# Routed mixture of experts: the block product leaves PSUM through ScalarE, and the expert gate moves to the last pass

## Chip, cores and metric

One core of one Trainium2 chip. The metric is the device time of one execution in microseconds (us), the median of several runs. Engines are named as in the profile: PE (TensorE), PEld (its weight loads), DVE (VectorE), ACT (ScalarE), POOL (GpSimd), SP (SyncE).

## What is computed

A transformer layer with adaptive layer norms: linear attention, then a mixture of experts. Two batches b of 1024 tokens, 512 features; in tiles of 128 tokens that is tiles 0 to 7 (batch 0) and 8 to 15 (batch 1). The part that the change touches:

```python
mod = (_silu(c) @ wmod).reshape(2, 6, 1, -1)      # six rows for each batch
sb, cb, gb = mod[:, 3], mod[:, 4], mod[:, 5]
gb = (2 * (gb >= 0) - 1) * jnp.maximum(jnp.abs(gb), 0.25)
...
h = _layernorm(x, axis=-1) * (1 + cb) + sb
# in the experts: top 2 of 8 by softmax, their weights normalised to sum 1
for e in range(8):
    out = out + combine[:, e, None] * (h @ Wa[e] @ Wb[e])
x = x + gb * out
```

`gb` (the expert gate) is a row of 512 numbers for each batch; `combine` is one number for each token and expert.

## The kernel before

Every product is done in fp32r with split operands (hi and lo parts, three products for one). The engines run programs of their own, in an order written out by hand, and meet at semaphores. TG = TB = 8 tiles a batch; NT = 16.

**Two ways through the experts.** Batch 0 is routed: `scatter_rows` writes for each chosen pair of token and expert a row of metadata into a table in HBM (where its result goes, which token, its weight). From it come 23 blocks (BLOCKS) of 128 rows, each of one expert. Batch 1 is dense: all eight experts for each tile (`experts_up`, `scale_up`, `transpose_s`, `experts_down`, `gate_ffn`, `add_ffn`).

**The block pipeline.** The 23 blocks are laid as slots into the dense steps 10 to 13 by the table SLOTS: two in step 10 (place d), seven in each of the other three, one in place a and pairs in b, c, d (step 13 ends with 21 and 22). The dense step i of PE (`dense_step`, L1820) runs experts_up(i), slots a, attention(i+1), slots b, the first half of experts_down(i-1) with slots c in its midst, its second half (L1765), slots d, transpose_h (L1497) and transpose_s (L1799). In slot s:
- PE: transposes block s+1 (L1673), multiplies block s by its Wa (`block_up`, L1682), and block s-1 by its Wb (`block_down`, L1695 to L1698) into one PSUM bank, y_ps. The latter waits until y of block s-2 has left the bank (y_ready).
- ACT: copy_xT(s+1) (L842), copy_up(s) (L847, the hi part), copy_wa(s+2) (L857, which first loads the expert number into a register, L856).
- DVE: rest_of_up(s) (L1250, the lo part), then gate_y(s-1) (L1257): takes y out of PSUM times the row's weight (meta_blk column 2) times the gate row (mods GB of batch 0) into one of three buffers y_blk.
- POOL: gather_block(s+3) (L614) and scatter_block(s-1) (L622), an indirect DMA that writes the rows of y_blk to `parts` in HBM.
- SP: the metadata of later blocks (L447).

**The end of a step.** ACT runs `split_hT` (L710) and `split_sT` (L837) behind its last slot. DVE runs `rest_of_hT` (L1030), `normalise_q` (L1133 to L1143, makes qz), `rest_of_s` (L1330), then in the next step `rest_of_qz`, `top2` (L1289 to L1314) and `scale_up` (L1321). PE goes on with experts_up of the next step, whose first half needs hT_hi alone; before the router's products (L1738) it waits for hT_lo, and behind them it transposes qz (L1627).

**The last pass.** When all scatters have landed (step 14 on SP), `load_parts` fetches for each tile of batch 0 the two halves (best and second expert) into part[n][0] and part[n][1]. `finish(n)` on DVE (L1270, L1272) adds both to x. Its places come from the table FINISH: finish 0 and 1 in step 14 ahead of slots c and gate_ffn (L1346); finish 2 in step 15 ahead of top2, 3 to 5 behind scale_up and ahead of gate_ffn; 6 and 7 behind the last rest_of_s, ahead of the last tile's ffn and add (L1462, L1464). SP stores each tile as it is ready. The last products of PE (L1896 to L1901, tile 15) wait for ffn_ready of tile 14, since they take the same bank.

Of the kernel before, what the change touches and what calls it, by code (L numbers as in the profile page):

```python
# [20 lines left out]
ALU = mybir.AluOpType  # L21
ACT = mybir.ActivationFunctionType
# [13 lines left out]
CA, SA, SB, CB, GA, GB = range(6)  # L36
# [4 lines left out]
def adaln_block(nc, x, c_cols, wq, wk, wv, wo, router, wa, wb, wmod, out):  # L41
# [32 lines left out]
    def at(name, shape, dt, offset):  # L74
        return nc.alloc_sbuf_tensor_at(name, shape, dt, offset=offset)
# [11 lines left out]
    BLOCKS = 2 * TG + E - 1  # L87
    PAIRS = 2 * TG * P
    TABLE_ROWS = (E + 1) * CAP
    XBLK, WBLK, YBLK, MBLK = 4, 3, 3, 5  # L90
# [3 lines left out]
    meta_blk = at("meta_blk", [P, BLOCKS, META], F32, BLOCK_AT + (XBLK + WBLK) * ROW)  # L94
# [5 lines left out]
    xq = at("xq", [P, NT, C], F32, XQ_AT)  # L100
# [19 lines left out]
    mods = at("mods", [P, 6, B, C], F32, MODS_AT)  # L120

    def stage(name, n, dt=F32, rows=1, shape=None):
        return at(name, shape or [P, rows * C], dt, STAGE_AT + n * ROW)
# [20 lines left out]
    y_blk = [stage("y_blk0", 5), stage("y_blk1", 6), stage("y_blk2", 9)]  # L144
# [10 lines left out]
    def row_at(name, offset):  # L155
        return at(name, [P, C], F32, offset)
# [4 lines left out]
    part = [[row_at(f"part{t}_{half}", part_at[2 * t + half]) for half in range(2)] for t in range(TG)]  # L161
# [81 lines left out]
    with ExitStack() as ctx:  # L243
# [12 lines left out]
        xT_ps, y_ps, up_ps = banks[6], banks[7], misc_ps[:, 272:272 + P]  # L256
        logit_ps, pos_ps, total_ps = misc_ps[:, 400:400 + E], misc_ps[:, 416:416 + E], misc_ps[:, 432:432 + E]

        def sem(name):
            return ctx.enter_context(nc.semaphore(name))  # L260
# [54 lines left out]
        blk_out = [sem(f"blk_out{n}") for n in range(YBLK)]  # L315
# [3 lines left out]
        y_mm, y_ready = sem("y_mm"), sem("y_ready")  # L319
# [6 lines left out]
        all_up_mm, s_ready, s_transposed = sem("all_up_mm"), sem("s_ready"), sem("s_transposed")  # L326
        sT_hi_ready, sT_lo_ready = sem("sT_hi_ready"), sem("sT_lo_ready")
        ffn_mm, ffn_ready, ffn_added, last_out_ready = (sem(s) for s in ("ffn_mm", "ffn_ready", "ffn_added", "last_out_ready"))
        half_added = sem("half_added")
        out_ready = sem("out_ready")  # L330

        pool_passed, dve_passed, act_passed = (sem(s) for s in ("pool_passed", "dve_passed", "act_passed"))
# [1 line left out]
        def wait(eng, s, value):  # L334

            if not (isinstance(value, int) and value <= 0):
                eng.wait_ge(s, value)
# [8 lines left out]
        def cols(j, width=P):  # L346
            return slice(j * width, (j + 1) * width)
# [15 lines left out]
        LAST_STEP = max(SLOTS)  # L363
# [22 lines left out]
        def dense(n):  # L386
            return NT + n - TG
# [303 lines left out]
        def _(act):  # L691
# [13 lines left out]
            def split_hT(m, last_read=None):  # L705
                act.wait_ge(h_transposed, m + 1)
                if last_read is not None:
                    act.wait_ge(*last_read)
                for g in range(2):
                    nc.scalar.activation(hT_hi[:, cols(g, C // 2)], hT_ps[:, cols(g, C // 2)], ACT.Copy).then_inc(hT_hi_ready, 1)  # L710
# [82 lines left out]
            def split_qz(n):  # L793
                act.wait_ge(qz_transposed, n + 1)
                wait(act, attn_mm, n)
                nc.scalar.activation(qzT_hi[:], t_ps[region(n)][:], ACT.Copy).then_inc(qzT_hi_ready, 1)
# [15 lines left out]
            def square_sum(n):  # L812
                act.wait_ge(h_ready, dense(n) + 1)
                wait(act, norm_ready, n)
                nc.scalar.activation(square[:], h[:], ACT.Square, accum_out=sq_sum[:]).then_inc(sq_ready, 1)

            def exp_gap(n):
                if n < TG:
                    act.wait_ge(gap_ready, n + 1)
                else:  # L820
                    act.wait_ge(combine_step, TOP2 * (n - TG) + 4)
                nc.scalar.activation(ratio[:], gap[:], ACT.Exp).then_inc(ratio_ready, 1)

            def copy_logits_T(n):
                act.wait_ge(logit_T_mm, n - TG + 1)
                nc.scalar.activation(logits_T[:], misc_ps[0:2 * E, 0:P], ACT.Copy).then_inc(logits_T_ready, 1)
# [7 lines left out]
            def split_sT(n):  # L834
                for j in range(NB):
                    act.wait_ge(s_transposed, NB * (n - TG) + j + 1)
                    nc.scalar.activation(sT_hi[:, j * EPB:(j + 1) * EPB, :], sT_ps[j][:], ACT.Copy).then_inc(sT_hi_ready, 1)  # L837

            def copy_xT(s):
                act.wait_ge(xT_mm, s + 1)  # L840
                wait(act, up_mm, s - 1)
                nc.scalar.activation(xT_blk[s % 2][:], xT_ps[:], ACT.Copy).then_inc(xT_ready, 1)  # L842

            def copy_up(s):
                act.wait_ge(up_mm, s + 1)
                wait(act, y_mm, s - 1)
                nc.scalar.activation(upT_hi[:, s % 2, :], up_ps, ACT.Copy).then_inc(up_hi_ready, 1)  # L847

            def copy_wa(s):

                if s >= WBLK:
                    act.wait_ge(up_mm, s - WBLK + 1)
                if s == 0:
                    act.wait_ge(tables_ready, 1)
                    act.wait_ge(wa_in, 32)
                e = act.value_load(blk_expert[0:1, s:s + 1], min_val=0, max_val=E - 1)  # L856
                nc.scalar.activation(wa_blk[:, s % WBLK, :].rearrange("p (k r) -> p k r", r=R),  # L857
                                     wa_f[:, :, bass.ds(e * R, R)], ACT.Copy).then_inc(wa_copied, 1)

            def block_slot(s):  # L860

                if s == 0:
                    copy_wa(0)
                    copy_wa(1)
                    copy_xT(0)
                if s + 1 < BLOCKS:
                    copy_xT(s + 1)
                copy_up(s)
                if s + 2 < BLOCKS:
                    copy_wa(s + 2)  # L870

# [17 lines left out]
            def dense_step(i):  # L889
                a, b, c, d = SLOTS.get(i, NO_SLOTS)  # L890
                copy_logits_T(i)
                if i + 1 < NT:
                    split_qz(i + 1)
                exp_gap(i)
                for s in a:
                    block_slot(s)
                for s in b:
                    block_slot(s)
                if i + 1 < NT:
                    square_sum(i + 1)  # L900
                for s in c + d:
                    block_slot(s)
                if i + 1 < NT:
                    split_hT(dense(i + 1))
                split_sT(i)

            copy_v(TB)
# [36 lines left out]
        def _(dve):  # L944
# [304 lines left out]
                wait(dve, y_mm, s - 1)  # L1249
                nc.vector.tensor_tensor(upT_lo[:, s % 2, :], up_ps, f32(upT_hi[:, s % 2, :]), ALU.subtract).then_inc(up_ready, 1)  # L1250

            def gate_y(s):

                dve.wait_ge(y_mm, s + 1)
                if s >= YBLK:
                    dve.wait_ge(blk_out[s % YBLK], 16 * (s // YBLK))
                nc.vector.scalar_tensor_tensor(out=y_blk[s % YBLK][:], in0=y_ps[:],  # L1257
                                               scalar=meta_blk[:, s, 2:3], in1=mods[:, GB, 0, :],
                                               op0=ALU.mult, op1=ALU.mult).then_inc(y_ready, 1)

            def block_slot(s):

                rest_of_up(s)
                if s >= 1:
                    gate_y(s - 1)

            def finish(n):

                dve.wait_ge(part_in[n // 2], 64)
                nc.vector.tensor_tensor(xq[:, n, :], xq[:, n, :], part[n][0][:], ALU.add).then_inc(half_added, 1)  # L1270
                dve.wait_ge(half_added, n + 1)
                nc.vector.tensor_tensor(xq[:, n, :], xq[:, n, :], part[n][1][:], ALU.add).then_inc(out_ready, 1)  # L1272

            def norm_2(n, between=()):

# [95 lines left out]
            def dense_step(i):  # L1371
                a, b, c, d = SLOTS.get(i, NO_SLOTS)
                if i + 1 < NT:
                    rest_of_qz(i + 1)
                if i == TG + 2:
                    make_tables()
                for n in FINISH.get(i, NO_SLOTS)[0]:
                    finish(n)
                top2(i)
                scale_up(i)  # L1380
                for s in a:
                    block_slot(s)
                if i + 1 < NT:
                    add_attention(i + 1)
                    norm_2(i + 1, [lambda s=s: block_slot(s) for s in b])
                for n in FINISH.get(i, NO_SLOTS)[1]:
                    finish(n)
                for s in c:
                    block_slot(s)
                gate_ffn(i - 1)  # L1390
                if i == TG + 2:
                    floor_gate_row(3, GB, 0)
                for s in d:
                    block_slot(s)
                if i + 1 < NT:
                    rest_of_hT(dense(i + 1))
                if i == LAST_STEP:
                    gate_y(BLOCKS - 1)
                if i + 2 < NT:
                    normalise_q(i + 2)  # L1400
                rest_of_s(i)
# [536 lines left out]
```

## Time and profile before

| | |
|---|---|
| median of 3 runs | 436.25 us (435.78 to 436.43) |
| profiled execution, its own time | 436.27 us |
| its span | 434.4 us |
| mean granted clock of PE | 0.996 of full speed |
| GpSimd busy, share of the span | 185.8 us, 43% |
| data moved | 47.60 MB, mean 110 GB/s |

The span is the time from the first to the last record of the execution; times in rows count from its start. Busy times of PE come from modelled ends, so two matmuls in a row overlap in their rows; the pitch between starts is what counts. In a row of the timeline "[0.64 <-DVE qz L1143]" means that the engine sat idle for 0.64 us before it, and that DVE's instruction of line 1143, which wrote qz, ended that. A row with x4 stands for four instructions in a row, with their joint length. An instruction that follows the one before it without such a bracket was not seen to wait.

### The profile page before, as it was taken

The numbers are of one execution on the slowest core, as the hardware profiler recorded it, in microseconds if no ns is written. First come the engines' busy times: TensorE is split into PE (matmuls) and PEld (weight loads), VectorE is DVE, ScalarE is ACT, GpSimd is POOL, SyncE is SP. The second block draws the span as 40 slices with busy tenths as digits, with TensorE's granted clock in tenths as the row PEclk, the third lists the DMA queues.
The fourth block names the chain that finished last, engine by engine and source line by source line (L and its number), as shares of the span: only waits on it lengthen the run. The fifth ranks groups of instructions, "written<-read, shape, count | busy, mean of one in ns | idle before, by whom it ended". The sixth has DMA issues, their size and how long they took to land.

```text
span 434.4 us, 6883 instructions
## 1 busy us (share of the span) xinstructions
PE 406.6 (94%) x2131; PEld 326.1 (75%) x2131; DVE 340.6 (78%) x738; ACT 161.5 (37%) x338; POOL 185.8 (43%) x225
## 2 busy tenths in 40 slices
PE   5999999899999999999998898979999999999996
PEld 2578777787778888888766676767887887877876
DVE  6778878878598999999999988887637637637796
ACT  1836555334323432332343251134443443442101
POOL 0044443433554654674660423172374374462211
PEclk9999999999999999999999899999999999999999
DMA  7999200000131032211222930035145145142934
GB/s 275 387 388 394 105 0 0 0 2 0 33 129 48 26 48 27 34 42 24 50 45 49 372 42 5 24 75 147 42 154 150 49 151 171 28 137 78 365 139 146
DMA packets 26225, 47.60 MB, mean 110 GB/s; under 512 B 6541, under 2 KB 6925, under 8 KB 26192
## 3 DMA queue, kind: packets, MB, share of 16 engines
q1 hardware_dynamic: 20848, 34.82, 25.4%
q0 software_dynamic: 4192, 10.26, 8.1%
q10 hardware_dynamic: 1152, 2.10, 1.3%
q8 instruction: 17, 0.28, 0.3%
q14 instruction: 16, 0.13, 0.1%
HBM read 36.51 MB, written 12.50 MB: 113 GB/s over the span
## 4 chain that ended last, share of the span: by engine, by line
PE 44%; DVE 28%; issue 11%; ACT 7%; POOL 5%; DMA 4%; ACTq 0%; SPq 0%; POOLq 0%; DVEq 0%
PE bank L1512 13%; PE bank L1682 4%; PE bank L1750 3%; DMA x_blk<-h_rows,meta_blk 3%; PE bank L1723 3%; PE bank L1724 2%; DVE bn L1006 2%; DVE den L1135 2%; ACT hT_hi L710 2%; DVE h L1025 2%; DVE q_ksum L1133 2%; PE bank L1673 2%; DVE xq L1154 2%; PE bank L1759 2%; PE bank L1760 2%
## 5 line engine op out<-in xcount | busy, mean ns | idle before, releaser
L1512 PE MATMUL bank<-w_hi,hT_hi 128*128 128x512 f32 x192 | 56.4, 415 | 0.0
L1512 PE MATMUL bank<-w_lo,hT_hi 128*128 128x512 f32 x192 | 51.8, 391 | 0.1
L1512 PE MATMUL bank<-w_hi,hT_lo 128*128 128x512 f32 x192 | 51.7, 391 | 0.0
L524 POOL TENSOR_SCALAR var_eps<-mean_var 128x1 f32<-128x1 f32 x24 | 14.9, 619 | 80.8 <-DVE mean_var L1009 80.2
L1512 PEld LDWEIGHTS bank<-w_lo,hT_hi 128*128 128x128 f32 x192 | 36.0, 188 | 8.6 <-DVE w_lo L1034 0.5
L1512 PEld LDWEIGHTS bank<-w_hi,hT_lo 128*128 128x128 f32 x192 | 36.0, 188 | 8.2 <-DVE hT_lo L1030 0.3
L622 POOL DMA_INDIRECT parts<-y_blk,meta_blk x23 | 23.8, 1035 | 40.5 <-DVE y_blk L1257 36.8
L1512 PEld LDWEIGHTS bank<-w_hi,hT_hi 128*128 128x128 f32 x192 | 33.4, 189 | 6.1 <-issue 1.4
L545 POOL TENSOR_TENSOR k_acc<-k_acc,k_sb 128x512 f32<-128x512 f32 x14 | 24.3, 1738 | 24.0 <-DVE k_sb L1060 24.0
L1025 DVE SCALAR_TENSOR_TENSOR h<-h,rstd,mods 128x512 f32<-128x512 f32 x24 | 24.6, 1023 | 9.8 <-POOL rstd L526 9.4
L614 POOL DMA_INDIRECT x_blk<-h_rows,meta_blk x23 | 23.8, 1033 | 15.0 <-DMA meta_blk<-slots 9.5
L710 ACT ACTIVATE hT_hi<-bank 128x256 fp32r<-128x256 f32 x48 | 15.6, 377 | 34.9 <-PE bank L1512 26.1
L1723 PE MATMUL bank<-wa_hi,hT_hi 128*128 128x512 f32 x64 | 27.9, 436 | 0.0
L1250 DVE TENSOR_TENSOR upT_lo<-bank,upT_hi 128x128 fp32r<-128x128 f32 x23 | 6.7, 292 | 25.6 <-ACT upT_hi L847 25.4
L1030 DVE TENSOR_TENSOR hT_lo<-bank,hT_hi 128x512 fp32r<-128x512 f32 x24 | 16.5, 687 | 12.1 <-ACT hT_hi L710 12.0
L1724 PE MATMUL bank<-wa_lo,hT_hi 128*128 128x512 f32 x64 | 25.6, 401 | 0.0
L1682 PE MATMUL bank<-xT_blk,wa_blk 128*128 128x128 f32 x184 | 24.5, 276 | 0.4 <-DVE upT_lo L1250 0.3
L1682 PEld LDWEIGHTS bank<-xT_blk,wa_blk 128*128 128x128 f32 x184 | 22.3, 192 | 1.0 <-issue 1.0
L603 POOL DMA_INDIRECT slots<-meta,slot x16 | 19.4, 1216 | 7.6 <-issue 4.0
L842 ACT ACTIVATE xT_blk<-bank 128x512 f32<-128x512 f32 x23 | 13.6, 592 | 24.4 <-PE bank L1673 24.4
L725 ACT ACTIVATE exp_k<-bank 128x512 f32<-128x512 f32 x16 | 9.6, 598 | 31.8 <-PE bank L1512 29.5
L987 DVE SCALAR_TENSOR_TENSOR mod_acc<-wmod_raw,silu_c,mod_acc 128x512 f32<-128x512 f32 x30 | 20.7, 746 | 0.4
(225 smaller groups left out, 1004.6 us busy)
## 6 DMA issues: line engine op xcount, KB each, us to landing
xq<-x SPq DMA_DIRECT2D x18, 256.0 KB, 4.1
wmod_raw<-wmod SPq DMA_DIRECT2D x4, 1024.0 KB, 15.0
part<-parts SPq DMA_DIRECT2D x16, 256.0 KB, 5.4
out<-xq SPq DMA_DIRECT2D x15, 256.0 KB, 2.6
wmod_raw<-wmod SPq DMA_DIRECT2D x4, 512.0 KB, 5.3
wo_f<-wo SPq DMA_DIRECT2D x2, 1024.0 KB, 11.0
wa_raw<-wa SPq DMA_DIRECT2D x1, 2048.0 KB, 17.0
xq<-x SPq DMA_DIRECT2D x1, 2048.0 KB, 19.6
```

What stands on the lines that cost most here:

```text
L545: nc.gpsimd.tensor_tensor(k_acc[:], k_acc[:], k_sb[:], ALU.add).then_inc(k_added, 1)
L603: nc.gpsimd.indirect_dma_start(out=slots[:, :], out_offset=bass.IndirectOffsetOnAxis(ap=slot[:, n % ROWS, k:k + 1], axis=0), in_=meta[:, n ...
L614: nc.gpsimd.indirect_dma_start(out=x_blk[:, s % XBLK, :], out_offset=None, in_=h_rows[:, :], in_offset=bass.IndirectOffsetOnAxis(ap=meta_b ...
L622: nc.gpsimd.indirect_dma_start(out=parts[:, :], out_offset=bass.IndirectOffsetOnAxis(ap=meta_blk[:, s, 0:1].bitcast(U32), axis=0), in_=y_b ...
L710: nc.scalar.activation(hT_hi[:, cols(g, C // 2)], hT_ps[:, cols(g, C // 2)], ACT.Copy).then_inc(hT_hi_ready, 1)
L987: last = nc.vector.scalar_tensor_tensor(out=acc[:], in0=wmod_raw[:, n, k, :], scalar=silu_c[:, k, b:b + 1], in1=acc[:], op0=ALU.mult, op1= ...
L1025: nc.vector.scalar_tensor_tensor(out=h[:], in0=h[:], scalar=rstd[:, 0:1], in1=shift, op0=ALU.mult, op1=ALU.add).then_inc(h_ready, 1)
L1030: nc.vector.tensor_tensor(hT_lo[:], hT_ps[:], f32(hT_hi[:]), ALU.subtract).then_inc(hT_lo_ready, 1)
L1512: last = mm(dst, part[:, cols(k)], w_of(k), start=(part is hi and w_of is w_hi_of and k == 0), stop=(part is passes[2][0] and w_of is pass ...
L1682: last = mm(up_ps, wa_blk[:, s % WBLK, cols(k)], xT_blk[s % 2][:, cols(k)], start=(k == 0), stop=(k == KC - 1))
L1723: mm(all_up_ps[j][:], hT_hi[:, cols(k)], wa_hi[:, k, cols(j, C)], start=(k == 0), stop=False)
L1724: mm(all_up_ps[j][:], hT_hi[:, cols(k)], wa_lo[:, k, cols(j, C)], start=False, stop=False)
```

## The change

ACT takes y of a block out of PSUM, scaled by the row's weight alone (`copy_y`), at a new place in its queue: behind copy_up(s) and ahead of copy_wa(s+2). For the last block it stands behind split_hT and ahead of split_sT. The waits are those of gate_y. DVE's gate_y goes. The gate row is applied in `finish`: the two halves are added to each other, multiplied by the gate row and added to x, three operations instead of two, each waiting for the one before.

```diff
+            def copy_y(s):
+
+                act.wait_ge(y_mm, s + 1)
+                if s >= YBLK:
+                    act.wait_ge(blk_out[s % YBLK], 16 * (s // YBLK))
+                nc.scalar.activation(y_blk[s % YBLK][:], y_ps[:], ACT.Copy, scale=meta_blk[:, s, 2:3]).then_inc(y_ready, 1)
+
...
                 copy_up(s)
+                if s >= 1:
+                    copy_y(s - 1)
                 if s + 2 < BLOCKS:
                     copy_wa(s + 2)
...
                     split_hT(dense(i + 1))
+                if i == LAST_STEP:
+                    copy_y(BLOCKS - 1)
                 split_sT(i)
...
-            def gate_y(s):
-
-                dve.wait_ge(y_mm, s + 1)
-                if s >= YBLK:
-                    dve.wait_ge(blk_out[s % YBLK], 16 * (s // YBLK))
-                nc.vector.scalar_tensor_tensor(out=y_blk[s % YBLK][:], in0=y_ps[:],
-                                               scalar=meta_blk[:, s, 2:3], in1=mods[:, GB, 0, :],
-                                               op0=ALU.mult, op1=ALU.mult).then_inc(y_ready, 1)
-
             def block_slot(s):
 
                 rest_of_up(s)
-                if s >= 1:
-                    gate_y(s - 1)
 
             def finish(n):
 
                 dve.wait_ge(part_in[n // 2], 64)
-                nc.vector.tensor_tensor(xq[:, n, :], xq[:, n, :], part[n][0][:], ALU.add).then_inc(half_added, 1)
+                both, other = part[n][0], part[n][1]
+                nc.vector.tensor_tensor(both[:], both[:], other[:], ALU.add).then_inc(half_added, 1)
                 dve.wait_ge(half_added, n + 1)
-                nc.vector.tensor_tensor(xq[:, n, :], xq[:, n, :], part[n][1][:], ALU.add).then_inc(out_ready, 1)
+                nc.vector.tensor_tensor(both[:], both[:], mods[:, GB, 0, :], ALU.mult).then_inc(part_gated, 1)
+                dve.wait_ge(part_gated, n + 1)
+                nc.vector.tensor_tensor(xq[:, n, :], xq[:, n, :], both[:], ALU.add).then_inc(out_ready, 1)
...
-                if i == LAST_STEP:
-                    gate_y(BLOCKS - 1)
                 if i + 2 < NT:
                     normalise_q(i + 2)
```

## Rows read from the trace of the kernel before

**Rows 1.** Page, part 1: busy us (share of the span), instructions.

```profile
PE 406.6 (94%) x2131; PEld 326.1 (75%) x2131; DVE 340.6 (78%) x738; ACT 161.5 (37%) x338; POOL 185.8 (43%) x225
```

**Rows 2.** Groups by line and form: busy us, mean ns, idle before.

```profile
L1257 DVE SCALAR_TENSOR_TENSOR y_blk<-bank,meta_blk,mods 128x512 f32<-128x512 f32 x23 | 17.3, 751 | 2.1 <-PE bank L1698 0.2
...
L796 ACT ACTIVATE qzT_hi<-bank 128x512 fp32r<-128x512 f32 x16 | 9.6, 597 | 27.8 <-PE bank L1627 27.8
...
L748 ACT ACTIVATE mod_acc<-wmod_raw,silu_c 128x512 f32 x6 | 4.1, 738 | 0.0
```

**Rows 3.** Windows: length, busy us (and count) by engine, granted clock, DMA.

```profile
310.00:330.00 20.00, 19.73 (x126) 16.64 (x125) 10.44 (x20) 11.05 (x24) 14.15 (x17) 1.00 0.41 131
410.00:420.00 10.00, 10.00 (x57) 8.13 (x56) 9.21 (x25) 2.50 (x8) 2.73 (x3) 1.00 0.62 233
```

**Rows 4.** Timeline of TensorE: start, us, operation, [idle before it <-releaser].

```profile
300.08 0.65 PE L1627 MATMUL bank<-ident,qz 128*128 128x128 f32 x4 [0.64 <-DVE qz L1143]
...
332.32 0.66 PE L1627 MATMUL bank<-ident,qz 128*128 128x128 f32 x4 [0.64 <-DVE qz L1143]
```

**Rows 5.** Timeline of ScalarE, end of step 11.

```profile
327.19 0.28 ACT L847 ACTIVATE upT_hi<-bank 128x128 fp32r<-128x128 f32 x1 [0.30 <-PE bank L1682]
327.82 0.63 ACT L857 ACTIVATE wa_blk<-wa_f 128x512 f32 x1 [0.35 <-issue]
328.36 0.64 ACT L710 ACTIVATE hT_hi<-bank 128x256 fp32r<-128x256 f32 x2
```

**Rows 6.** Timeline of VectorE, end of step 11.

```profile
327.89 0.75 DVE L1257 SCALAR_TENSOR_TENSOR y_blk<-bank,meta_blk,mods 128x512 f32<-128x512 f32 x1
329.04 0.69 DVE L1030 TENSOR_TENSOR hT_lo<-bank,hT_hi 128x512 fp32r<-128x512 f32 x1 [0.39 <-ACT hT_hi L710]
```

**Rows 7.** Timeline of TensorE, between two pairs of slots in step 11.

```profile
321.26 2.05 PE L1765 MATMUL bank<-wb_hi,sT_lo 128*128 128x512 f32 x8
```

**Rows 8.** Timeline of VectorE, steps 14 and 15.

```profile
409.55 0.68 DVE L1270 TENSOR_TENSOR xq<-xq,part 128x512 f32<-128x512 f32 x1
410.26 0.69 DVE L1272 TENSOR_TENSOR xq<-xq,part 128x512 f32<-128x512 f32 x1
410.87 0.69 DVE L1270 TENSOR_TENSOR xq<-xq,part 128x512 f32<-128x512 f32 x1
...
412.80 0.68 DVE L1030 TENSOR_TENSOR hT_lo<-bank,hT_hi 128x512 fp32r<-128x512 f32 x1
...
418.84 1.29 DVE L1321 TENSOR_TENSOR s_sb<-bank,combine 128x512 f32<-128x512 f32 x2 [0.22 <-PE bank L1750]
...
424.23 0.69 DVE L1346 TENSOR_TENSOR ffn<-bank,mods 128x512 f32<-128x512 f32 x1
425.29 1.29 DVE L1330 TENSOR_TENSOR sT_lo<-bank,sT_hi 128x512 fp32r<-128x512 f32 x2 [0.38 <-ACT sT_hi L837]
...
431.88 0.42 DVE L1464 TENSOR_TENSOR xq<-xq,ffn 128x256 f32<-128x256 f32 x1
```

**Rows 9.** Timeline of TensorE, steps 14 and 15.

```profile
414.02 0.22 PE L1738 MATMUL bank<-hT_hi,router 128*16 128x128 f32 x1
...
416.31 0.39 PE L1723 MATMUL bank<-wa_hi,hT_hi 128*128 128x512 f32 x1
...
425.40 0.36 PE L1896 MATMUL bank<-wb_hi,sT_hi 128*128 128x256 f32 x1 [0.34 <-ACT sT_hi L837]
```

**Rows 10.** TensorE around two waits: timeline rows, then windows as in rows 3.

```profile
245.28 0.27 PE L1738 MATMUL bank<-hT_hi,router 128*16 128x128 f32 x1 [1.44 <-DVE logits L1172]
...
248.98 0.40 PE L1723 MATMUL bank<-wa_hi,hT_hi 128*128 128x512 f32 x1
...
291.41 0.63 PE L1673 MATMUL bank<-ident,x_blk 128*128 128x128 f32 x4 [2.43 <-ACT xT_blk L842]
...
246.00:247.00 1.00, 1.00 (x5) 0.86 (x4) 0.93 (x4) 0.27 (x1) 0.92 (x2) 0.50 1.04 430
...
291.00:292.00 1.00, 0.59 (x6) 0.62 (x7) 1.00 (x1) 0.26 (x1) 0.91 (x1) 1.00 0.14 49
```

More of the change, by code:

```diff
@@ L328, in adaln_block @@
         ffn_mm, ffn_ready, ffn_added, last_out_ready = (sem(s) for s in ("ffn_mm", "ffn_ready", "ffn_added", "last_out_ready"))
-        half_added = sem("half_added")
+        half_added, part_gated = sem("half_added"), sem("part_gated")
         out_ready = sem("out_ready")
```

## The prediction

> **What bounds the kernel now.** I read the page first. TensorE is busy for 94% of the span, VectorE (DVE) for 78%, ScalarE (ACT) for 37% [rows 1]. That average invites the guess that moving 23 products of 0.75 us, 17.3 us in all [rows 2], from DVE to ACT must pay. It has to be read by stage. The change touches two stages. In the routed stage (steps 10 to 13) one step takes 32.24 us (from one transpose of qz at 300.08 to the next at 332.32 [rows 4]), and TensorE is busy for 19.73 of 20 us in the stretch 310 to 330, DVE for 10.44 and ACT for 11.05 [rows 3]: DVE isn't the limit there. In the last stage it nearly is: 9.21 of 10 us in 410 to 420 [rows 3].
>
> So I looked next at the few places where TensorE waits in the routed stage. At the end of each of steps 10, 11 and 12 it waits about 0.64 us for DVE's qz; two of the three stand in [rows 4]. Step 11 shows why. ACT copies up (327.19), waits for the expert number of the next weights and copies them (327.82), and only then splits hT (328.36) [rows 5]. DVE has finished y_blk at 328.64 and waits 0.39 us for that split; then come hT_lo at 329.04 [rows 6] and, back to back, the steps of normalise_q that end in qz and release the transpose at 332.32 [rows 4]. The link that sets the step is ACT's queue, not the y product on DVE.
>
> **The change, part by part.**
>
> *Removed from DVE in the routed stage:* 23 times 0.75 us. Worth nothing at the step ends, since hT_lo waited for ACT anyway [rows 6]; inside a step TensorE is the cover. At the two places in step 13 where TensorE itself waits briefly for a y (before L1695 of the last block, and before the second half of L1799) ACT does the same work at the same moment. ACT's plain copy of this size out of PSUM takes 0.60 us, a scaled one out of SBUF 0.74 [rows 2], against 0.75 on DVE: a gain of 0 to 0.3 us over both, taken as 0.
>
> *Added to ACT's queue:* copy_y(s-1) stands between copy_up(s) and copy_wa(s+2). It waits for y_mm, the end of the block's second product, which on TensorE comes after the first one. ACT started copy_up at 327.19, DVE started y_blk at 327.89 [rows 5, 6], so copy_y starts 0.70 us later than copy_up. What is queued behind it now starts from there: the expert number and wa_blk came 0.63 us after copy_up's start [rows 5] and will come 0.63 us after copy_y's, as long as copy_y itself passes its place on within that time (0.60 to 0.74 long, with some overlap, so it does). Hence wa_blk, hT_hi, hT_lo and qz are each 0.70 us late, and TensorE already waits for qz: plus 0.70 us in each of steps 10, 11, 12, which are built alike [rows 4]. That is **2.1 us**. Step 13 has no copy_wa in its last two slots and waits for no qz: 0. Bounds: 0 if something gives the delay back (nothing in rows 4 to 6 does), 0.75 a step if copy_y's length shows in full, so 0 to 2.3 us.
>
> Inside a pair of slots, the second copy_xT and copy_up come some 0.4 us later than now, but what they write is wanted only in the next slot, and the least that TensorE has between two pairs is the eight products of L1765, 2.05 us [rows 7]. Taken as 0; as a bound, 0.4 for each of the about 10 pairs, 4 us. POOL's scatter waits for y_ready, which comes at the same moment as before; the meta_blk read only changes engine. 0.
>
> *Added to DVE in the last pass:* one product more for each of 8 tiles. The pitch from one add to the next that depends on it is 0.71 us (409.55 to 410.26), and to the independent one 0.61 (to 410.87) [rows 8]. So a finish goes from 1.32 to 2.03 us, plus 0.71. Where it lies:
> - finish 0 and 1 stand ahead of hT_lo (412.80, 0.68 long) [rows 8]. It ends at 413.48 + 1.42 = 414.90, and TensorE wants it for the router at 414.02 [rows 9]: it stalls 0.9 us.
> - finish 2 stands ahead of top2, so scale_up moves from 418.84 by 3 x 0.71, less the 0.22 us that it waited for TensorE [rows 8]: 420.75. That ends near 422.0, and transpose_s wants it only some 3 us later.
> - finish 3, 4 and 5 stand ahead of gate_ffn (424.23, which waited some 0.2 us for TensorE) [rows 8]: 424.23 + 1.91 + 2.13 - 0.2 = 428.07. It ends at 428.76. TensorE's last products wait for that (ffn_ready), since the bank is the same: they start at 428.8 instead of 425.40 [rows 9], **3.4 us** later. The stall of 0.9 lies inside this; TensorE, which was through with transpose_s at 425.40 - 0.34 = 425.06 [rows 9], then sits idle from 425.96 to 428.8, about 2.85 us.
> - finish 6 and 7 then run beside the last products. The two subtractions of rest_of_s (1.29 us long, a pitch of 1.2 [rows 8]) come first, so DVE is through with the finishes at 428.07 + 0.61 + 1.2 + 4.06 = 433.95 and with the first half of the last tile at 434.8, just when TensorE ends (6.0 us after its start: now 425.40 [rows 9], and DVE's last ffn right in front of the last add at 431.88 [rows 8]). So 3.4 us stays at the end; the last add moves from 431.88 [rows 8] to 435.3, and the 2.1 us from its end to the end of the span stay as they are.
> Bounds for the last stage: below, 0 (if the finishes found idle time on DVE; 9.21 of 10 us busy speaks against it); above, 5.7, all eight pitches.
>
> *TensorE's clock after that idle time.* The granted clock stood at its lower level (1.2 GHz) at 246 to 247 us, behind a wait of 1.44 us that followed very small matmuls; it stayed at 2.4 GHz behind a wait of 2.43 us, in the stretch 291 to 292 [rows 10]. The same sequence, from the router's first matmul to the third large one behind the small transpose, took 3.70 us at 245.28 and 2.29 at 414.02 [rows 9, 10]: a fall costs 1.4 us. Mine is longer than either wait, so neither row is the nearer: ends 0 and 1.4, and the middle is taken, 0.7. The Trainium skill (TensorE: Matmul & The Clock Gate, "Part 1: The HAM clock gate") says that recent activity alone grants the full clock and that an idle stretch takes it back; by that rule the fall happens, and the sum would be 0.7 higher (first rival).
>
> **The sum:** 2.1 + 3.4 + 0.7 = 6.2 us. The profiled execution took 436.27 us (span 434.4 and 1.87 around it), 0.02 from the median of 436.25; so 442.5 us. Without the clock's fall 441.8, with it 443.2.
>
> **Rivals.**
> - *All as above, and the clock falls in full*, ahead of the last products: 443.2. For: my 2.85 us is the longest wait in the stages read. Against: 2.43 us did nothing [rows 10]. *Or it doesn't fall*: 441.8. These are the two ends of the forecast; 0.40 and 0.29.
> - *Only the last pass costs.* ACT is busy for 11.05 of 20 us [rows 3] and takes the copy in its stride; a step end stays as it is. 436.3 + 3.4 + 0.7 = 440.4. Against: 0.39 us of DVE waiting for ACT [rows 6]. Chance 0.10.
> - *Only the steps cost.* The third operation in a finish hides, as part of it may be waiting for the parts' transfers anyway: 438.4. Against: no finish waits for one now [rows 8]. Chance 0.06.
> - *ACT becomes the bound in the slots.* Each of the about 10 pairs then passes the 0.4 us by which its second copies are late on to TensorE, half of it or all: 2 to 4 us more, about 445. Against: the other products between pairs. Chance 0.10.
> - *Faster.* If ACT had hT_hi ready before DVE ends y_blk, hT_lo would start up to 1.2 us earlier and TensorE's 0.65 us waits for qz would go: minus 1.9, with the two y waits minus 2.2. It decides in the last slot of steps 10 to 12, at the point where hT_hi ends before 328.6; and the last pass must then cost under 2.2. 434.1 to 436. Against: ACT's queue order, which the change makes longer. Chance 0.03. No change within 0.2%: a mixture of the same, 0.02.
> - *It doesn't do what it says* (the scaled copy slower than any row, over 1 us): falls under ACT as the bound.
>
> **How the numbers follow.** The forecast has 0.69, both ends of the clock's price in it. From the cases: faster 0.03, within 0.2% (0.9 us, about what a measurement of this kernel can tell from no change) 0.02, slower 0.95. The range reaches from under the case of the last pass alone, 439.8, to near ACT as the bound, 444.6; it leaves out the 438.4, the faster cases and half of that bound.
>
> **What would show it.** Right: in steps 10 to 12 the wait before the transpose of qz about 1.3 us instead of 0.65; DVE's hT_lo waiting some 1.8 us for ACT's hT_hi; hT_hi following wa_blk without a gap; DVE about 12 us less busy in all (23 x 0.75 less 8 x 0.7); in the last stage a stall of 0.9 before the router's matmuls and one of about 2.9 us before L1896, ended by DVE's ffn. Wrong: an unchanged wait for qz, waits for ACT inside the slots, or a last stage that isn't longer by about 3.4 us.

## The result and the profile after

The changed kernel took 442.69 us in the median of four runs (441.73 to 443.31), against 436.34 for the kernel before: a ratio of 1.0146 (95% interval 1.0133 to 1.016). It is slower by 6.35 us. Its profiled execution took 442.38 us, span 440.6, which is 6.2 us over the span of before.

The page of the changed kernel, part 1, answers to [rows 1]:

```profile
PE 408.6 (93%) x2131; PEld 327.5 (74%) x2131; DVE 328.7 (75%) x723; ACT 174.7 (40%) x361; POOL 185.8 (42%) x225
```

DVE is busy for 328.7 us where it was 340.6, ACT for 174.7 where it was 161.5. The transfer of work happened as announced, and the time went up all the same.

The groups by line and form of the changed kernel, ACT (busy us, mean ns, idle before), answer to [rows 2]:

```profile
L854 ACT ACTIVATE y_blk<-bank,meta_blk 128x512 f32<-128x512 f32 x23 | 15.8, 688 | 8.2 <-PE bank L1699 7.7
...
L864 ACT ACTIVATE wa_blk<-wa_f 128x512 f32 x23 | 14.5, 631 | 1.0 <-issue 1.0
```

The same group of the kernel before:

```profile
L857 ACT ACTIVATE wa_blk<-wa_f 128x512 f32 x23 | 14.5, 632 | 7.7 <-issue 7.7
```

The scaled copy out of PSUM takes 0.688 us. The weights' copy (L864) hardly waits for its expert number any more: 1.0 us of idle time ahead of it in all; before it was 7.7.

**Step ends.** TensorE in the timeline of the changed kernel (start, us, operation, idle before), for step 10 and the end of step 11; it answers to [rows 4]:

```profile
295.47 0.60 PE L1498 MATMUL bank<-ident,h 128*128 128x128 f32 x4
...
297.26 0.50 PE L1724 MATMUL bank<-wa_hi,hT_hi 128*128 128x512 f32 x1 [0.19 <-ACT hT_hi L710]
...
300.80 0.66 PE L1628 MATMUL bank<-ident,qz 128*128 128x128 f32 x4 [0.95 <-DVE qz L1154]
...
333.79 0.66 PE L1628 MATMUL bank<-ident,qz 128*128 128x128 f32 x4 [0.94 <-DVE qz L1154]
```

From the transpose of h to that of qz it is 5.33 us (295.47 to 300.80). Before it was 4.64 (295.44 to 300.08). The first product of before stood in its trace at

```profile
296.86 0.47 PE L1723 MATMUL bank<-wa_hi,hT_hi 128*128 128x512 f32 x1
```

So it came 1.42 us behind the transpose of h, and comes 1.79 behind it now: 0.37 us of the delay lie there, of which 0.19 shows as a new wait for ACT's hT_hi. The other 0.32 lie ahead of the transpose of qz, where the wait is 0.95 instead of 0.64. ACT at the end of step 11 of the changed kernel, which answers to [rows 5]:

```profile
328.07 0.27 ACT L847 ACTIVATE upT_hi<-bank 128x128 fp32r<-128x128 f32 x1
328.67 0.69 ACT L854 ACTIVATE y_blk<-bank,meta_blk 128x512 f32<-128x512 f32 x1 [0.33 <-PE bank L1699]
329.30 0.63 ACT L864 ACTIVATE wa_blk<-wa_f 128x512 f32 x1
329.83 0.64 ACT L710 ACTIVATE hT_hi<-bank 128x256 fp32r<-128x256 f32 x2
```

copy_up, then a wait for the product, copy_y, 0.63 us later the weights, 0.53 later hT_hi. And DVE of the same stretch, which answers to [rows 6]:

```profile
330.50 0.69 DVE L1041 TENSOR_TENSOR hT_lo<-bank,hT_hi 128x512 fp32r<-128x512 f32 x1 [1.84 <-ACT hT_hi L710]
```

DVE, rid of y_blk, waits 1.84 us for ACT where it waited 0.39. The waits of TensorE between 290 and 412 us in the changed kernel (us in total, times, longest):

```profile
PE bank L1628 <- DVE qz L1154: 2.8, 3, 1.0
...
PE bank L1724 <- ACT hT_hi L710: 0.6, 3, 0.2
PE bank L1674 <- DMA x_blk<-h_rows,meta_blk: 0.5, 2, 0.2
PE bank L1696 <- ACT y_blk L854: 0.4, 1, 0.4
PE bank L1800 <- ACT y_blk L854: 0.3, 1, 0.3
```

The wait for the rows of x_blk that POOL gathers was 0.97 us in the execution of before (0.27, 0.34 and 0.36). It is shorter here. The two waits for y_blk were there before too, for DVE (0.48 and 0.41 us, now 0.41 and 0.34).

**Last stage.** DVE of the changed kernel, to set beside [rows 8]:

```profile
410.91 0.68 DVE L1271 TENSOR_TENSOR part<-part,part 128x512 f32<-128x512 f32 x1
...
412.96 0.68 DVE L1271 TENSOR_TENSOR part<-part,part 128x512 f32<-128x512 f32 x1
...
415.62 0.68 DVE L1041 TENSOR_TENSOR hT_lo<-bank,hT_hi 128x512 fp32r<-128x512 f32 x1
...
429.56 0.68 DVE L1349 TENSOR_TENSOR ffn<-bank,mods 128x512 f32<-128x512 f32 x1
...
437.61 0.42 DVE L1463 TENSOR_TENSOR ffn<-bank,mods 128x256 f32<-128x256 f32 x1 [1.16 <-PE bank L1902]
438.07 0.43 DVE L1465 TENSOR_TENSOR xq<-xq,ffn 128x256 f32<-128x256 f32 x1
```

A finish takes 2.05 us (410.91 to 412.96) instead of 1.32. TensorE of the same stage, which answers to [rows 9]:

```profile
416.35 0.23 PE L1739 MATMUL bank<-hT_hi,router 128*16 128x128 f32 x1 [0.81 <-DVE hT_lo L1041]
...
430.30 0.58 PE L1897 MATMUL bank<-wb_hi,sT_hi 128*128 128x256 f32 x1 [2.88 <-DVE ffn L1349]
```

It waits 0.81 us for hT_lo ahead of the router and 2.88 us for DVE's ffn ahead of its last products. Its granted clock behind that wait, by windows (length, busy us and count, clock, DMA share, GB/s):

```profile
430.00:432.00 2.00, 1.70 (x8) 0.50 0.35 131
432.00:434.00 2.00, 2.00 (x14) 0.71 0.35 131
434.00:436.00 2.00, 2.00 (x19) 1.00 0.37 131
```

The clock is at 0.50, its lower level of 1.2 GHz, after the wait, and back at 1.00 by 434 us. DVE's last ffn starts at 437.61, 7.31 us after TensorE's start at 430.30; before it was 6.02 (425.40 to 431.42):

```profile
431.42 0.42 DVE L1462 TENSOR_TENSOR ffn<-bank,mods 128x256 f32<-128x256 f32 x1 [1.39 <-PE bank L1901]
```

The 6.2 us by stage, between three marks that stand in each trace, the transpose of h in step 10 (L1498), the one in step 14, and DVE's last add (L1465):

| from to | before | changed | difference |
|---|---|---|---|
| h of step 10 to h of step 14 | 115.41 (295.44 to 410.85) | 116.75 (295.47 to 412.22) | 1.34 |
| h of step 14 to the last add | 21.03 (to 431.88) | 25.85 (to 438.07) | 4.82 |

### The profile page after: what moved, and what is told of

The parts are those of the page before. It is cut to its first block, busy times and chain, and to the rows that moved or that the text cites. A ratio compares the mean times of both kernels' runs of the same rounds, so it can differ in the third digit from the quotient of the medians.

```text
span 440.6 us, 6891 instructions
## 1 busy us (share of the span) xinstructions
PE 408.6 (93%) x2131; PEld 327.5 (74%) x2131; DVE 328.7 (75%) x723; ACT 174.7 (40%) x361; POOL 185.8 (42%) x225
## 4 chain that ended last, share of the span: by engine, by line
PE 42%; DVE 31%; issue 10%; ACT 7%; POOL 5%; DMA 3%; ACTq 0%; SPq 0%; POOLq 0%; DVEq 0%
PE bank L1513 13%; PE bank L1683 4%; PE bank L1751 2%; PE bank L1724 2%; PE bank L1674 2%; DVE bn L1017 2%; DVE h L1036 2%; DVE den L1146 2%; ACT hT_hi L710 2%; DVE q_ksum L1144 2%; PE bank L1725 2%; DVE xq L1165 2%; PE bank L1492 2%; POOL var_eps L524 2%; DMA x_blk<-h_rows,meta_blk 1%
```

## The experiments

Each kernel was profiled once and, but for one, timed against the kernel before on the same chip, in the same job. For the two halves, the late weights and the kernel kept busy its median was 436.49 us, for the other four 436.31. Where a difference is given beside a ratio, it is worked out from the ratio; it isn't exactly the difference of the medians.

### One half of the change at a time

The copy on ACT alone: the changed kernel with the finish of before.

```diff
-                nc.vector.tensor_tensor(both[:], both[:], other[:], ALU.add)
-                nc.vector.tensor_tensor(both[:], both[:], mods[:, GB, 0, :], ALU.mult)
-                nc.vector.tensor_tensor(xq[:, n, :], xq[:, n, :], both[:], ALU.add)
+                nc.vector.tensor_tensor(xq[:, n, :], xq[:, n, :], part[n][0][:], ALU.add)
+                nc.vector.tensor_tensor(xq[:, n, :], xq[:, n, :], part[n][1][:], ALU.add)
```

> The changed kernel with the two-operation finish of before: the routed half of the result is left without its gate row, which leaves out the 8 extra products of DVE and nothing else. Theory (two separate costs, ACT's queue at the step ends and DVE in the last pass): the waits for qz stay at 0.94 us, the last stage is as before, in all 1.4 us over the kernel before, 437.7. Rival (the whole cost lies in the last pass): 436.3. Rival (the step ends cost the full 2.1 of the forecast, with nothing given back): 438.4.

Measured: 437.97 us, ratio 1.0043 (1.0024 to 1.0062), so 1.9 us over before (1.0 to 2.7; the medians differ by 1.5). TensorE at the end of step 10:

```profile
295.44 0.60 PE L1495 MATMUL bank<-ident,h 128*128 128x128 f32 x4
...
300.76 0.66 PE L1625 MATMUL bank<-ident,qz 128*128 128x128 f32 x4 [0.95 <-DVE qz L1154]
```

5.32 us from h to qz, as in the changed kernel. DVE's last add starts at

```profile
433.64 0.42 DVE L1462 TENSOR_TENSOR xq<-xq,ffn 128x256 f32<-128x256 f32 x1
```

which is 21.03 us after the h of step 14 (412.61), exactly as before. The step ends cost what they cost by themselves.

The late gate alone: gate_y stays on DVE, without the gate row, and finish has three operations.

```diff
-                nc.vector.scalar_tensor_tensor(out=y_blk[s % YBLK][:], in0=y_ps[:],
-                                               scalar=meta_blk[:, s, 2:3], in1=mods[:, GB, 0, :],
-                                               op0=ALU.mult, op1=ALU.mult)
+                nc.vector.tensor_scalar(y_blk[s % YBLK][:], y_ps[:], meta_blk[:, s, 2:3], None, ALU.mult)
```

> The other half alone: y leaves PSUM on DVE in gate_y's place, times the row's weight, and finish has its three operations. Theory: step ends as before (0.64 us), in the last stage TensorE waits 2.9 us ahead of its last products and its clock falls: 3.5 and 1.3 over the kernel before, 441.1 (439.8 if the clock stays up). The two costs add up: this and the ACT-copy-only kernel together exceed the kernel before by as much as the change does, 6.3. Rival (the costs share a cause, as a later end of the scatters): each alone costs nearly all or nearly nothing.

Measured: 442.04 us, ratio 1.0128 (1.0095 to 1.016), 5.6 us over before (4.1 to 7.0). The step end, then the end of the last wait, in TensorE's timeline:

```profile
296.26 0.60 PE L1499 MATMUL bank<-ident,h 128*128 128x128 f32 x4
...
300.89 0.66 PE L1629 MATMUL bank<-ident,qz 128*128 128x128 f32 x4 [0.63 <-DVE qz L1143]
```

```profile
430.26 0.39 PE L1898 MATMUL bank<-wb_hi,sT_hi 128*128 128x256 f32 x1 [2.87 <-DVE ffn L1348]
```

4.63 us from h to qz, as before; a wait of 2.87 for ffn. The two halves add to 7.5 us (7.0 by the medians), each with an interval of a microsecond or more, against 6.35 for the change: the sum holds within those, and each half shows its own cost at its own place. The rival of a shared cause falls.

### ACT's order at the step end

The weights' copy of a step's last slot goes behind split_hT and split_sT.

```diff
                 copy_y(s - 1)
-                if s + 2 < BLOCKS:
+                if s + 2 < BLOCKS and not late_wa:
                     copy_wa(s + 2)
...
                 split_sT(i)
+                if d and d[-1] + 2 < BLOCKS:
+                    copy_wa(d[-1] + 2)
```

> The changed kernel, with copy_wa of a step's last slot moved behind split_hT and split_sT, so that copy_y alone stands ahead of split_hT. Theory (ACT's queue order sets the step end): hT_hi starts 0.53 to 0.6 us earlier in steps 10, 11 and 12, the waits for qz go from 0.94 to about 0.4, 1.2 to 1.7 us off: 441.0 to 441.5. Rival (copy_y itself, its wait for the product or its length, sets it, the weights' copy hides): hT_hi no earlier, 442.7.

Measured: 440.46 us, ratio 1.0103 (1.0081 to 1.0125), some 1.9 us under the changed kernel's ratio of 1.0146, and the two intervals don't meet. ACT at the end of step 11:

```profile
328.24 0.69 ACT L854 ACTIVATE y_blk<-bank,meta_blk 128x512 f32<-128x512 f32 x1 [0.39 <-PE bank L1701]
328.82 0.65 ACT L710 ACTIVATE hT_hi<-bank 128x256 fp32r<-128x256 f32 x2
```

hT_hi follows copy_y by 0.58 us, where it was 1.16 (328.67 to 329.83); from h to qz TensorE takes 4.75 us (328.04 to 332.79) where the changed kernel took 5.32. So most of the 0.69 a step was the weights' copy held behind copy_y. The wait for qz did not fall to 0.4 us as expected: it measured 0.83. Most of the gain lies ahead of the first product, which in step 10 of this kernel comes 1.35 us behind the transpose of h instead of 1.79, without a wait for hT_hi.

Does copy_y's own length matter? The row's weight is left out, so that the copy is a plain one.

```diff
-                nc.scalar.activation(y_blk[s % YBLK][:], y_ps[:], ACT.Copy, scale=meta_blk[:, s, 2:3])
+                nc.scalar.activation(y_blk[s % YBLK][:], y_ps[:], ACT.Copy)
```

> The changed kernel with the row's weight left out of copy_y: an ACT copy of 0.60 us in place of 0.69. Theory (the load of the expert number, 0.63 us from copy_y's start, holds wa_blk, not copy_y's length): wa_blk still starts 0.63 us behind copy_y, hT_hi as late as before, 442.4 to 442.7. Rival (the length counts): wa_blk 0.54 us behind copy_y's start, the waits for qz 0.85, some 0.3 us off in all.

Measured: 442.86 us in one run, which lies among the changed kernel's own (441.73 to 443.31). ACT at the end of step 11:

```profile
329.05 0.60 ACT L854 ACTIVATE y_blk<-bank 128x512 f32<-128x512 f32 x1 [0.42 <-PE bank L1699]
329.68 0.63 ACT L864 ACTIVATE wa_blk<-wa_f 128x512 f32 x1
```

The copy takes 0.60 us, and the weights' copy starts 0.63 us behind its start, as it did behind the one of 0.69. Ahead of it in the kernel before stood a copy of 0.28 us, with the same distance (327.19 to 327.82 [rows 5]). So that distance isn't the copy's length. What copy_wa issues between the two is the load of the expert number into a register, which would fill it; that load wasn't tried by itself, so this reason is argued and not shown. The difference of 0.09 us between the two copies agrees with the Trainium skill (ScalarE: Activation LUTs, "What ACT_TABLE_LOAD costs"), which says that an operand given as a pointer to one number for each partition adds some 93 ns.

### The clock behind the last wait

Eleven products that nobody reads, into a free bank, in TensorE's wait for ffn.

```diff
             n = NT - 1
+            for r in range(11):
+                mm(all_up_ps[0][:], hT_hi[:, cols(r % KC)], wa_hi[:, r % KC, cols(0, C)], start=True, stop=True)
             pe.wait_ge(ffn_ready, n - TG)
```

> The changed kernel with 11 more matmuls of 128x512 into a free bank, in the 2.9 us in which TensorE waits for ffn ahead of its last products; their results are not used. Theory (the clock's fall is a cost of its own, 1.3 us): granted clock 1.0 to the end, the last products take 6.0 us and not 7.3, 441.4. Rival (the last products were slower for another reason, as waits for sT_lo or DVE's use of the banks): 442.7 or above.

Measured: 441.97 us, ratio 1.0129 (1.0105 to 1.0152); its interval overlaps that of the changed kernel, so the time alone decides nothing. The trace does, and so does the mean clock: 0.996 in all four runs, where the changed kernel shows 0.992 in three of four. Timeline, then windows of TensorE:

```profile
428.15 2.75 PE L1892 MATMUL bank<-wa_hi,hT_hi 128*128 128x512 f32 x11
431.26 0.39 PE L1899 MATMUL bank<-wb_hi,sT_hi 128*128 128x256 f32 x1 [0.36 <-DVE ffn L1349]
```

```profile
429.00:432.00 3.00, 2.64 (x15) 1.00 0.41 156
432.00:435.00 3.00, 3.00 (x28) 1.00 0.30 106
```

The clock stays at 1.00. From TensorE's start to DVE's last ffn it is 6.09 us (431.26 to 437.35) instead of 7.31, and the last stage, from h to the last add, takes 24.60 us instead of 25.85. The fall cost 1.25 us in that stage. It isn't always as cheap: in the profiled executions of the late gate alone and of the plain copy, with waits of 2.87 and 2.89 us, the clock fell too, the way from TensorE's start to DVE's last ffn took 7.55 us in both and the last stage 26.08, 1.47 us over 24.61. And it doesn't happen each time: the kernel with the late weights had the same wait of 2.87 us, and in its profiled execution the clock stayed:

```profile
427.00:429.00 2.00, 0.17 (x1) 1.00 0.33 126
429.00:431.00 2.00, 2.00 (x18) 1.00 0.35 131
```

Its last stage took 24.61 us (410.76 to 435.37), as with the extra products. So three of the four profiled executions with this wait had the fall. Of the six runs of the late weights two show a mean clock of 0.992 and four one of 0.996; of the changed kernel's four runs three show 0.992 and one 0.995, and that one is the fastest (441.73). The Trainium skill (TensorE: Matmul & The Clock Gate, "Part 1: The HAM clock gate") says that the chip's observation runs on by itself and doesn't begin anew with the kernel, so that a transition comes at another point from run to run. These traces agree in so far as one and the same wait ends in a fall in one execution and not in another; they don't show what decides it.

### Where the last pass bounds

Finish 5 goes behind the last rest_of_s, so that ffn of tile 14 is gated 2 us earlier.

```diff
-        FINISH = {14: ((), (0, 1)), 15: ((2,), (3, 4, 5))}
+        FINISH = {14: ((), (0, 1)), 15: ((2,), (3, 4))}
...
-            for n in range(TG - 2, TG):
+            for n in range(TG - 3, TG):
                 finish(n)
```

SP's store of tile 5 moves along, behind that of tile 14.

> The changed kernel with finish 5 moved from ahead of gate_ffn of tile 14 to behind the last rest_of_s, and nothing left out. Theory (DVE's sum of work in the last stage is the bound, the wait for ffn is only where it shows): TensorE's wait of 2.9 us shrinks to about 0.8, the clock stays up, but DVE ends its finishes as late as before the edit; only the 1.2 us that DVE waited for TensorE at the end goes: 441.2 to 441.5. Rival (the place of the finishes ahead of the ffn gate is the cost): 3 to 4 us off, 439.

Measured: 441.58 us, ratio 1.012 (1.0103 to 1.0138). TensorE, then DVE at the end:

```profile
429.71 0.39 PE L1897 MATMUL bank<-wb_hi,sT_hi 128*128 128x256 f32 x1 [0.85 <-DVE ffn L1349]
```

```profile
437.85 0.42 DVE L1463 TENSOR_TENSOR ffn<-bank,mods 128x256 f32<-128x256 f32 x1
438.30 0.42 DVE L1465 TENSOR_TENSOR xq<-xq,ffn 128x256 f32<-128x256 f32 x1
```

TensorE waits 0.85 us instead of 2.88, and it gains nothing but the clock: the last stage takes 24.61 us (413.69 to 438.30), the same as with the wait and a full clock. (The clock stayed up in this profiled execution, mean 0.996; its other three runs show 0.993, and no trace shows where it fell in them.) DVE goes from one instruction to the next without a wait for TensorE. So 3.58 us (24.61 less 21.03) is the price of DVE's sum of work; the wait for ffn is only where TensorE shows it. DVE's own sum agrees: the eight finishes grew by 0.73 us each, 5.8 in all, and of that some 2.0 were taken up by waits that DVE had before and no longer has (1.39 ahead of the last ffn, 0.38 and 0.22 in [rows 8]), which leaves 3.8.

### A version faster than both

The step end is a chain on DVE behind hT_lo, and in the kernel before DVE idles in the slots ahead of it. normalise_q is cut in three: the product goes ahead of the first slot of place d, the sum and the two small steps ahead of the second, qz stays.

```diff
+                q_parts_left = normalise_q_parts(i + 2) if i + 2 < NT else []
                 for s in d:
+                    if q_parts_left:
+                        q_parts_left.pop(0)()
                     block_slot(s)
...
-                if i + 2 < NT:
-                    normalise_q(i + 2)
+                for part_of in q_parts_left:
+                    part_of()
                 rest_of_s(i)
```

> The kernel before, with normalise_q of the steps with slots in three pieces: the product with ksum ahead of the first slot of place d, the sum with the two small steps ahead of the second, and only qz in its old place; DVE idles there. Theory (the chain hT_hi, hT_lo, five steps to qz ends each step): the waits of 0.64 us for qz go in steps 10 to 12, 1.9 us off, 434.4. Rival (the work put into the slots makes upT_lo or y late and TensorE waits there): no gain, 436.3 or above.

Measured: 433.79 us, ratio 0.9948 (0.9935 to 0.9962), 2.3 us faster than the kernel before (2.5 by the medians). TensorE, then DVE at the end of step 11:

```profile
326.78 0.60 PE L1515 MATMUL bank<-ident,h 128*128 128x128 f32 x4
...
330.60 0.60 PE L1645 MATMUL bank<-ident,qz 128*128 128x128 f32 x4
```

```profile
322.94 0.68 DVE L1142 TENSOR_TENSOR q_ksum<-xq,mods 128x512 f32<-128x512 f32 x1
...
325.03 0.68 DVE L1147 TENSOR_REDUCE den<-q_ksum 128x16 f32<-128x512 f32 x1
...
328.14 0.69 DVE L1030 TENSOR_TENSOR hT_lo<-bank,hT_hi 128x512 fp32r<-128x512 f32 x1 [0.40 <-ACT hT_hi L710]
328.75 0.68 DVE L1158 TENSOR_TENSOR qz<-xq,z 128x512 f32<-128x512 f32 x1
```

The transpose of qz has no wait; from h to qz it is 3.82 us instead of 4.63. The product (L1142) and the sum (L1147), with the two small steps that follow it, lie in time that was idle, and qz follows hT_lo at once.

The changed kernel with all three edits (late weights, early pieces, finish 5 behind):

> The changed kernel with the late copy of the weights, the early pieces of normalise_q and finish 5 behind rest_of_s together. Theory: no wait for qz is left (2.8 us), the x1.2 us at the end goes too; what stays over the kernel before is the last pass on DVE, 3.5, less the 1.9 that the kernel before itself waits: 438.0. Rival (DVE, freed of y, lets the later step run ahead as well): under 436.3.

Measured: 437.21 us, ratio 1.001 (0.9995 to 1.0024): 0.4 us over before (0.9 by the medians), and not distinguishable from it. The profiled execution was the slowest of twelve runs, and shows why single traces need care here:

```profile
291.67 1.09 PE L1694 MATMUL bank<-ident,x_blk 128*128 128x128 f32 x4 [2.45 <-ACT xT_blk L842]
...
321.66 0.66 PE L1694 MATMUL bank<-ident,x_blk 128*128 128x128 f32 x4 [1.65 <-DMA x_blk<-h_rows,meta_blk]
...
333.40 0.60 PE L1648 MATMUL bank<-ident,qz 128*128 128x128 f32 x4
```

No wait for qz, but 1.65 us for one gather. And the clock fell behind the wait of 2.45 us: the windows show 0.50 from 292 to 295 us, and from this transpose to that of h (296.90) it is 5.23 us, where the kernel before took 4.03 (291.41 to 295.44) behind a wait of 2.43 us and with the full clock. In the nine other profiled executions the clock stayed up behind this wait, of 2.39 to 2.48 us. Its last stage took 24.61 us (410.49 to 435.10). So the waits for qz can be removed with the copy on ACT too, and what it buys in the slots doesn't pay for 3.58 us in the last pass; the same early pieces without the change are 2.7 us faster by the ratios, 3.4 by the medians.

## Why the prediction came out

The forecast was 442.5 us, measured 442.69. Step by step it is less exact than that: the two places and their mechanisms were right, the closeness of the number is in part luck.

- **What bounds each stage.** Held. The y product on DVE was worth nothing: the kernel with the copy on ACT alone is slower, not faster, though DVE has 17.3 us less to do in the slots.
- **ACT's queue, 0.70 us in each of steps 10 to 12, 2.1 us.** Held. From h to qz 0.69 us more in step 10 and as much in the others (5.33 and 5.32 in steps 10 and 11), removed for the most part by moving the weights' copy. The argument that copy_y's place and not its length counts held as well, by the plain copy, for lengths of 0.60 and 0.69 us. DVE's wait of 1.8 us for hT_hi came (1.84). The 1.3 us before qz didn't come as said: it was 0.95, since 0.37 us of the delay lie ahead of the first product, which needs hT_hi as well. DVE was 11.9 us less busy (12 was said).
- **Nothing else in the routed stage.** Missed, by 0.7 us in this pair of traces. The stage cost 1.34 us instead of 2.1. Waits for the gathered rows were 0.97 us in the one execution and 0.45 in the other, the two y waits of step 13 were 0.14 us shorter, and some 0.1 is left. The prediction took one execution's stalls as fixed. In kernels with the same routed stage as the changed one but for the copy's scale these waits add to 0 (plain copy), 0.68 (copy alone), 1.02 (kept busy) and 1.74 us (finish 5 behind); in the three with y on DVE to 0.97, 0.90 and 1.01. The mean of all is near 0.9 us on either side, so nothing points to the change as their cause, but the spread is wider with the copy on ACT, and why isn't shown. With the waits for gathers taken off in both, the stage is 1.86 us longer, near the 2.1 of the forecast.
- **The last pass, 3.4 us.** Held: 3.58, the stall ahead of the router 0.81 (0.9 was said) and the one ahead of the last products 2.88 (2.85). A finish took 2.05 us (2.03). The cause was put a little too narrowly, as the wait for ffn: moving that wait away gained nothing while DVE was full. The prediction had seen that DVE and TensorE end together at 434.8, and that is why its number was right. One reading in that sum has no row: ahead of 424.23 [rows 8] shows no wait for TensorE; the 0.2 us taken off there are too small to matter.
- **The clock, 0.7 us between 0 and 1.4.** The fall happened in the profiled execution and cost 1.24, near the upper end. It was a mean over a chance, not a size. The estimate of a fall's price from [rows 9] and [rows 10], 1.4 us, was good: 1.24 to 1.47 in three traces. The evidence taken for no fall was weaker than it looked: the wait of 2.43 us had none in the one trace at hand, and of the ten traces there now are, one shows a fall at that place. The prediction let the rule say outright that the fall happens; of the four traces with the wait of 2.9 us three show it and one doesn't.
- **The sum.** 2.1 + 3.4 + 0.7 was forecast; 1.34 + 3.58 + 1.24 was measured in one pair of executions. The first term was 0.76 too high, the other two 0.18 and 0.54 too low; that they cancel is luck.

Of the rivals, "only the last pass costs" and "only the steps cost" are excluded by the two halves, and ACT as the bound in the slots by the traces: the waits of TensorE for ACT are the 0.6 us for hT_hi at the step ends, the one of 2.5 us at the start of the routed stage, which was there before, and the two for y_blk in step 13, which DVE held up by 0.14 us more. Why a gather is late in one execution and not in another stays open.

## What to carry to other kernels

Moving work to a less busy engine pays only if the queue that takes it isn't the one that releases the critical chain. Read which engine ended the wait at the stage's end, and what lies in its queue between; a new instruction costs there the delay of its own release, even if it is short. An operation taken out of a loop hidden under TensorE and put into the last pass is paid in full, since nothing covers the end. Where the engine idles in the loop, move the links of the chain there instead.

## What the runs showed of the hardware

A wait of TensorE of the same length (2.87 to 2.89 us) was followed by a lower clock in three profiled executions and not in a fourth, and the price of a fall was 1.24 to 1.47 us. A wait of 2.45 us had a fall behind it in one execution, those of 2.39 to 2.48 at the same place in the nine others had none. The fall at 246 us [rows 10] is such a lottery too: in the profiled executions of the last two experiments, with the same wait of 1.44 and 1.45 us ahead of the router, the clock stayed at 1.00. Among the runs of the kernel before that stand beside the halves, the late weights and the kernel kept busy, those with a mean clock of 0.999 or more took 434.87 to 435.62 us, those at 0.995 or 0.996 436.03 to 437.32, those at 0.991 or 0.992 437.92 and 438.89. So a part of a spread of 1% between runs of one unchanged program can be read off the mean granted clock. In the other 17 runs of it the groups come closer: 435.07 at 1.000, 435.72 to 437.13 at 0.995 or 0.996, 437.22 and 437.43 at 0.991.

With an activation of 0.6 to 0.7 us ahead of it, the weights' copy with its register load hardly leaves ACT idle: the idle time ahead of it went from 7.7 us in all to 1.0.
